# A fused cross-attention and MLP stage with its work in another order on TensorE, ScalarE, VectorE and GpSimd

## What was changed

The pieces of each engine's body are put in another order. TensorE: `front` moves ahead of `turn`, `mean` ahead of `scores`, `attend` ahead of `hidden`, and `back` from the beginning of the step to behind `hidden`. ScalarE: the copies out of the filter (`filtered`) move from the end of step x to behind the selection in step x+1; `norm` moves from the end of a quad's FILTERED step to the beginning of the next; `front` stands ahead of `keep_turned`, and `keep_mean` and `keep_attended` ahead of `take` and `gelus`. GpSimd makes the first norm's scale last in its step. VectorE does the outgoing film and the first norm's statistics behind rounds 3 to 6 in place of rounds 0 to 5, and the incoming film one round earlier. No operation, size or buffer is changed.

```diff
--- before.py
+++ after.py
@@ -1291,12 +1291,11 @@
     for x in range(FIRST_STEP, LAST_STEP):
         odd, piece = x % 2, filter_piece(x)
         q = quad_at(x, TURNED)
-        if q is not None:
-            order.add("turned", q)
         if half_there(x + 2):
             for k in FRONT[odd]:
                 order.add(*k, (x + 2) // 2)
         if q is not None:
+            order.add("turned", q)
             for c in range(4):
                 order.add("hidden", q, c)
         if piece:
@@ -1593,18 +1592,18 @@
                 q = quad_at(x, FILM_OUT)
                 if q is not None:
                     film_out(q)
+                front(x + 2)
+                turning = quad_at(x, TURNED)
+                if turning is not None:
+                    turn(turning)
+                mean(x - 1)
+                scores(x + 1)
+                attend(x - 1)
+                if turning is not None:
+                    hidden(turning)
                 q = quad_at(x, BACK)
                 if q is not None:
                     back(q)
-                turning = quad_at(x, TURNED)
-                if turning is not None:
-                    turn(turning)
-                front(x + 2)
-                scores(x + 1)
-                mean(x - 1)
-                if turning is not None:
-                    hidden(turning)
-                attend(x - 1)
                 if piece:
                     filter_tokens(*piece)
             steps_of(body)
@@ -1734,29 +1733,28 @@
                 apply(t, [total[:, u, k, :] for k in range(QT)], mv2[:, u, :, 1:2], nbl[:, u, :, :]).then_inc(last_ready, 1)
 
             def body(x):
-                piece = filter_piece(x)
                 selection(x - 1)
+                piece = filter_piece(x - 1)
+                if piece:
+                    filtered(*piece)
+                turning = quad_at(x, TURNED)
+                if turning is not None:
+                    norm(turning)
                 q = quad_at(x, -2)
                 if q is not None:
                     normed_x(q)
-                turning = quad_at(x, TURNED)
+                front(x + 2)
                 if turning is not None:
                     keep_turned(turning)
                 q = quad_at(x, LAST)
                 if q is not None:
                     last_norm(q)
-                front(x + 2)
                 exps(x)
+                keep_mean(x - 1)
                 take(x + 1)
-                keep_mean(x - 1)
+                keep_attended(x - 1)
                 if turning is not None:
                     gelus(turning)
-                keep_attended(x - 1)
-                if piece:
-                    filtered(*piece)
-                q = quad_at(x, FILTERED)
-                if q is not None:
-                    norm(q)
             steps_of(body)
 
         @block.gpsimd
@@ -1847,9 +1845,6 @@
                 q = quad_at(x, 0)
                 if q is not None:
                     norm_in(q)
-                q = quad_at(x, FILTERED)
-                if q is not None:
-                    rstd_and_bias(mv1[:, q % 2, :, :], nbf[:, q % 2, :, :], first_stats, first_rstd, q)
                 q = quad_at(x, SECOND)
                 if q is not None:
                     rstd_and_bias(mv2[:, q % 2, :, :], nbl[:, q % 2, :, :], last_stats, last_rstd, q)
@@ -1859,6 +1854,9 @@
                 q = quad_at(x, LAST)
                 if q is not None:
                     weigh(q)
+                q = quad_at(x, FILTERED)
+                if q is not None:
+                    rstd_and_bias(mv1[:, q % 2, :, :], nbf[:, q % 2, :, :], first_stats, first_rstd, q)
                 if x == FIRST_STEP:
                     consts = Steps(pool, pool_consts)
                     for to, value in ((minus_scale[:, :], -scale), (far[:, :], -128.0),
@@ -1978,13 +1976,9 @@
 
                 out, back, ahead = quad_at(x, FILTERED), quad_at(x, SECOND), quad_at(x, -3)
                 if i == 0:
-                    if out is not None:
-                        out_scale(out)
                     if back is not None:
                         second(back)
                 if i == 1:
-                    if out is not None:
-                        out_shift(out)
                     if back is not None:
                         last_stats_of(back)
                 if i == 2:
@@ -1994,20 +1988,23 @@
                 if i == 3:
                     inverse(x - 1)
                     if out is not None:
-                        first(out)
+                        out_scale(out)
                 if i == 4:
                     if out is not None:
-                        first_stats_of(out)
+                        out_shift(out)
                     if ahead is not None:
                         stats_of(ahead)
+                    in_scale(x - 2)
                 if i == 5:
                     if out is not None:
-                        first_means(out)
+                        first(out)
                     if ahead is not None:
                         means_of(ahead)
-                    in_scale(x - 2)
+                    in_shift(x - 2)
                 if i == 6:
-                    in_shift(x - 2)
+                    if out is not None:
+                        first_stats_of(out)
+                        first_means(out)
 
             def body(x):
                 if x == FIRST_STEP + 1:
```

## The program it belongs to

```python
def _L1_xattn_ref(x_text, x_vision, ...):            # x_text = layernorm(x), x_vision = ctx_768
    Q = (x_text @ Wq).reshape(Bb, Tt, H, DH); K = (x_vision @ Wk).reshape(Bb, Gg, H, DH)
    scores = einsum('bthd,bghd->bhtg', Q, K) / sqrt(DH)
    topv, topi = jax.lax.top_k(scores, 32)            # the best 32 of 64 keys, 4 heads
    probs = softmax(topv)
    attn_mean = zeros_like(scores).at[..., topi].set(probs).mean(axis=1)
    c_t = einsum('btg,bgd->btd', attn_mean, x_vision @ Wv) * text_mask[..., None]
    x = layernorm(x_text, g_norm_in, b_norm_in)
    scale_in, shift_in = split(c_t @ W_film_in + b_film_in, 2)
    x = x * (1.0 + mod_gate * scale_in) + mod_gate * shift_in
    y = s4d(x, ...)                                   # a filter along the 64 tokens, one per feature
    scale_out, shift_out = split(c_t @ W_film_out + b_film_out, 2)
    y = y * (1.0 + mod_gate * scale_out) + mod_gate * shift_out
    xt = x_text + y
    h = layernorm(xt, g_ffn, b_ffn)
    h = gelu(h @ W1 + b1, approximate=False) @ W2 + b2
    return layernorm(xt + h, g_norm_out, b_norm_out)
```

## Baseline

| what | value |
|---|---|
| time, median of 3 | 1438.53 us (1435.88 to 1445.72) |
| the profiled execution's own time | 1442.45 us |
| its span | 1440.7 us |
| granted TensorE clock, mean | 0.868 of full speed |
| busy, whole span: PE / DVE / ACT / POOL | 1145.8 / 1047.5 / 818.1 / 467.3 us |
| 980 to 1060 us, inside the stage: PE / DVE / ACT / POOL | 67.50 / 62.97 / 52.90 / 42.42 of 80 us, clock 0.89 |
| `film_in` (L1536) of one step, at 1021.39 us | 1.13 us |
| `back` (L1586) of one quad, at 1026.12 us | 5.55 us |
| one GELU of `gelus` (L1728), four to a quad | 0.69 us |

### Its profile

The page is one execution under the profiler, slowest core; times in us unless marked ns, Lnnn a source line. Parts: engine busy times, 40 slices in busy tenths (PEclk is TensorE's granted clock), DMA queues, the critical chain, the costliest instruction groups (busy, mean ns, idle before and its releaser), DMA issues. The chain is left out here.

```text
span 1440.7 us, 37648 instructions
## 1 busy us (share of the span) xinstructions
PE 1145.8 (80%) x14207; PEld 778.4 (54%) x14207; DVE 1047.5 (73%) x4876; ACT 818.1 (57%) x1499; POOL 467.3 (32%) x672
## 2 busy tenths in 40 slices
PE   1779999999994686575957898978898878797855
PEld 0355666666664332231944576766676666675633
DVE  1489787877789679979539978778777869684226
ACT  1366766666662369866525544557566666664441
POOL 0123333333332000000034434445555556554360
PEclk9989999999996798888976657799879999988977
DMA  7101010101000900000000801000000001000010
GB/s 202 26 15 28 16 29 15 29 15 28 22 9 19 99 0 0 0 0 0 0 12 6 129 7 51 7 8 15 15 14 8 22 2 35 2 16 8 10 29 5
DMA packets 74561, 34.46 MB, mean 24 GB/s; under 512 B 47338, under 2 KB 71348, under 8 KB 74388
## 3 DMA queue, kind: packets, MB, share of 16 engines
q1 hardware_dynamic: 74388, 32.14, 10.9%
HBM read 23.55 MB, written 8.59 MB: 22 GB/s over the span
## 5 line engine op out<-in xcount | busy, mean ns | idle before, releaser
L2036 DVE MATCH_REPLACE8 sa_rest<-sa_m,sa_rest 128x64 f32<-128x64 f32 x768 | 150.4, 209 | 0.0
L787 POOL TENSOR_TENSOR at_pr<-at_sd,at_sm 128x512 f32<-128x512 f32 x64 | 66.7, 1042 | 209.1 <-DVE at_sm L862 209.1
L2034 DVE MAX8 sa_m<-sa_rest 128x8 f32<-128x64 f32 x768 | 106.0, 210 | 0.4
L1807 POOL TENSOR_TENSOR sa_rest<-sa_so,sa_rest 128x512 f32<-128x512 f32 x32 | 40.6, 1268 | 184.3 <-ACT sa_rest L1671 96.4
L1564 PE MATMUL sa_ring<-sa_xc,mix_tb 64*64 64x32 f32 (+3 forms) x4096 | 86.1, 258 | 10.9 <-issue 10.8
L642 PEld LDWEIGHTS at_ring<-s_wo,at_ct 128*128 128x128 f32 x512 | 65.2, 199 | 50.0 <-ACT at_vq L683 24.6
L1564 PEld LDWEIGHTS sa_ring<-sa_xc,mix_tb 64*64 64x64 f32 x4096 | 83.0, 163 | 16.0 <-issue 14.4
L642 PE MATMUL at_ring<-s_wo,at_ct 128*128 128x128 f32 x512 | 76.8, 295 | 16.5 <-ACT at_vq L683 11.4
L1586 PE MATMUL sa_d<-g_w,sa_hid 128*128 128x128 f32 x512 | 71.8, 307 | 22.7 <-DVE sa_xq L1933 20.2
L861 DVE TENSOR_REDUCE at_sm<-at_sd 128x8 f32<-128x512 f32 x64 | 43.6, 682 | 63.3 <-ACT at_sd L753 62.9
L1476 PE MATMUL sa_ring<-sa_ht,g_m 128*96 128x512 f32 x128 | 77.8, 741 | 10.8 <-ACT sa_ht L1639 10.8
(11 more groups left out here) (306 smaller groups left out, 3116.9 us busy)
## 6 DMA issues: line engine op xcount, KB each, us to landing
skewed_taps<-g_taps_sb SPq DMA_DIRECT2D x1, 4096.0 KB, 34.8
mix_tb<-skewed_taps SPq DMA_DIRECT2D x16, 256.0 KB, 6.2
out<-g_x SPq DMA_DIRECT2D x16, 256.0 KB, 2.6
at_ctxn<-in_ctx SPq DMA_DIRECT2D x16, 192.0 KB, 2.6
sa_ctxn<-in_ctx SPq DMA_DIRECT2D x16, 192.0 KB
at_mk<-mask_rows SPq DMA_DIRECT2D x16, 128.0 KB, 2.9
at_mk<-mask_rows SPq DMA_DIRECT2D x32, 64.0 KB, 2.9
g_x<-in_x SPq DMA_DIRECT2D x2, 512.0 KB, 6.1
```

The lines of the kernel that those rows point to most:

```text
L787: pool.tensor_tensor(pr[:, n % 2, :, :], sd[:, n % DEEP, :, :], sm[:, n % DEEP, :].unsqueeze(2).to_broadcast([P, 8, SEQ]), ALU.mult).then_ ...
L2034: last = dve.max(m8[:, par, k, k8, :], src[:, k, :])
L2036: last = dve.match_replace(r[:, k, :], m8[:, par, k, k8, :], src[:, k, :], GONE)
```

## Forecast, written ahead of the run

TensorE was taken as the busiest engine, 67.5 of 80 us; 8.2 us of waits removed less 5.7 us returned gave 2.5 us a period, 20 us over eight: 1414 us, range 1378 to 1440 us.

## Measured

The kernel now needs 3.5% more time.

The changed kernel takes 1491.65 us (median of 4 runs, 1480.95 to 1494.38) against 1439.31 us of the kernel before: a ratio of 1.0347, 95% interval 1.0294 to 1.0400. The forecast was 1414 us. The profiled execution has a span of 1479.2 us at a mean granted clock of 0.857, against 1440.7 us at 0.868.

A forecast was written before the change was run, and what follows sets the result against it.

The forecast's parts named there:

- The wait for the norm: TensorE's `front` in even steps waits for ScalarE's first norm: about 2.3 us behind a filter, 3.4 us otherwise, 5.7 us a period.
- Its named way to the other side: Even steps' norm later still, its selection waiting for VectorE's last round: 3 us in each of 16 steps, 1462 us; slower 0.11.
- the sentence that `attend`'s wait goes: On TensorE, `attend` waits 9.9 us behind `mean`; with `scores` now between them, this wait was to go.
- what goes: TensorE's waits of `back` 18.0 us, `attend` 9.9, `scores` 7.9 and the film product 5.3: together 41.1 us, 8.2 a period.
- The few more that VectorE was to give: VectorE, no longer held by the filter's copies, may give a few us more beyond the 20 us; no exact size given.

## Looking back

### Why the prediction was wrong

The forecast was 1414 us, with a gain in the middle of the stage, where the work repeats every four steps, of 2.5 us for each such period: 8.2 us of waits that go less 5.7 us of a wait that comes. Measured was 1491.65 us. The numbers below compare five periods of equal work, 370.2 us before and 411.8 us after. A period before takes 74 us and not about 80, so the waits that were to go were 7.8 us of each; that is a small error.

**The main cause is the place of the MLP's second product.** With this one move made in the kernel before and nothing else, the time is 1492.94 against 1429.44 us, a ratio of 1.0409 where the whole change has 1.0347. With this move undone in the changed kernel, and VectorE's order with it, since VectorE's outgoing film releases the bank, it is 1467.59 us, a ratio of 1.0236; how much of that return VectorE's order makes is not known. At the start of the even step the product had covered the time in which ScalarE loads its table, makes the selection and norms the next quad. Behind the step's other work it covers nothing: with that move alone TensorE waits for the norm 34.3 us in five periods, where it had not waited at all, and its work, the same as before, takes 342.9 in place of 313.1 us at a granted clock of 0.80 in place of 0.88.

**The wait for the norm was forecast rightly.** The prediction put it at 5.7 us a period, from ScalarE's rows: 2.3 us behind a filter and 3.4 us in the other even step. Measured were 28.7 us in five, 5.7 us a period, with single waits of 2.51 and 3.48 us. Its named way to the other side, a norm that comes later still, did not happen.

**The first step that failed is the clock, which was no term of the sum.** The prediction counted waits alone and took TensorE's work as fixed. For the same work TensorE was busy 335.3 us after and 313.1 us before, 4.4 us a period, more than half of the 8.3 us that a period lost. The clock fell behind the new waits: with that for the norm filled by three products that compute nothing the other work came back to 314.9 us, and the kernel took 1476.49 us (ratio 1.0249 in place of 1.0347, intervals that overlap a little).

**The second is the wait of the mean, which was missing too.** It rose from 0.7 to 18.1 us, 3.5 us a period. The second product ends late, VectorE's sum with it stands in the first round of the next step and waits up to 5.4 us, and the probabilities follow three rounds later; and the mean, now ahead of the scores, asks for them sooner. With the product late but the mean at its old place behind the scores, the mean waits 0.9 us; with the mean early but the product and VectorE's order put back, it waits 5.9 us. So a third of this wait comes without the late product, and the whole of it needs both. That VectorE's late sum is the reason for the rest is read from the trace and was not tried by itself. When the norm was made early in the changed kernel, the mean's wait grew to 31.6 us, and the kernel took 1478.96 us (ratio 1.0332).

**The third is the sentence that `attend`'s wait goes.** The prediction put `scores` between the mean and `attend` and took 2.0 us a period off. The wait rose by 1.1 us a period (8.6 to 14.1 us). `attend` needs ScalarE's copy of the mean, and ahead of it ScalarE has the exponentials (2.01 us), as before, and now the last norm (1.65 us) too, which the change puts behind the copies of `front` in place of ahead of them. That is read from the timeline and was not tried by itself. With the second product and VectorE's order put back this wait is 18.8 us, so it belongs to the other moves.

**The rest of "what goes" was right:** the waits of the second product, the scores and the film product, 30.5 us in five periods before, went. The balance of a period is then -3.6 - 1.4 - 1.0 for these and -0.5 for the transposes of the first norm (2.4 us in five periods before, none after), +5.7 for the norm, +3.5 for the mean, +1.1 for `attend` and +4.4 for the clock: +8.2 us, where the prediction had -2.5 us. The few more that VectorE was to give did not come: its waits for the filter's copies fell from 38.5 to 7.9 us in the five periods, but it then waited 26.9 us for the late product, and for the copies of the scores 25.5 in place of 4.9 us.

**What stays open.** With the second product at its old place and VectorE's order put back, the remaining moves cost 2.4%: TensorE's idle time is then that of before, and its work is 21.6 us longer in five periods. Which move lowers the clock there was not tried. Above the kernel before measured beside each, the product alone costs 63 us, those remaining moves 38 us and the whole change 52 us. These do not add, and why is open. At the end of the program, behind the last selection, the transposes of the first norm (`turn`) wait 13.1 us in place of 5.2 us, since that norm is now made a step later; that was read from the traces only.

### What to carry to other kernels

A piece of work that waits in front of a bank may be the one that covers the next piece's wait: before it is moved, look at what its successor asks for, and when that is ready if nothing stands ahead of it. Count a new idle gap of TensorE twice, once for itself and once for the slower work behind it, and follow a late product to the engine that reads it, and from there to what that engine makes later in the same step. Removing one of several waits that end close together moves the time little: with the norm's 28.7 us gone, five periods gained 15.7 us, and the ratio to the kernel before went from 1.0347 to 1.0332.

### What the runs showed of the hardware

The clock of TensorE was a term as large as the waits: 22.2 us of busy time beside 19.4 us of idle time. Behind a wait of 3.48 us the two products of `front` took 3.34 us at a granted clock down to 0.50, and 1.88 us at 1.00. It needed no longer wait than the kernel before had: there the second product waited up to 3.6 us once in four steps and took 5.96 us behind that wait, against 3.81 us where it had not waited. After the change there are two waits for the norm in four steps, and more of the mean and of `attend`. The two rows of before:

```profile
1205.77 3.81 PE L1586 MATMUL sa_d<-g_w,sa_hid 128*128 128x128 f32 x32
...
1247.13 5.96 PE L1586 MATMUL sa_d<-g_w,sa_hid 128*128 128x128 f32 x32 [3.59 <-DVE sa_xq L1933]
```

The Trainium skill, "TensorE: Matmul & The Clock Gate", section "HAM oscillation — how this bites in real kernels", describes a matmul kernel in which the waits for DMAs between bursts of matmuls throttle the engine again, so that the next burst begins at the slow clock and pays for it. This case's trace agrees, with waits for ScalarE and GpSimd in place of DMAs: the granted clock was 0.50 behind them, and the same work took 22.2 us longer, of the 41.6 us that five periods lost.

Work that computes nothing won time in the changed kernel: three products of 128 by 512 into a bank that is overwritten next raised the mean clock of the span from 0.857 to 0.886 and made five periods 8.7 us shorter. The kernel's median was 1476.49 us in place of 1491.65 us, with intervals of the ratio that overlap a little. Twice as many outlasted the wait and cost more than the clock gave: 1503.87 us.
